# One DMA queue instead of two: the decay store and the Toeplitz rows behind the mixer's inputs, the expert weights behind them

## The chip, the cores and the metric

The kernel runs on all 8 cores of one Trainium2 chip. Each core takes one sequence of the batch (256 tokens by 256 features, f32) and holds its own copy of every weight; the cores never talk to each other. The metric is the device time in microseconds of the slowest core. Names used below: PE is TensorE, ACT is ScalarE, DVE is VectorE, POOL is GpSimd, and SP is SyncE, which here only waits and issues transfers. A "q" behind a name (SPq, ACTq) is an engine's sequencer.

## The reference, cut to what matters

Three sublayers, each followed by a layer norm:

```python
# 1. state-space mixer
xn = layernorm(x) * ln_g + ln_b
x_proj, z = split(xn @ W_in.T + b_in); z = silu(z)
dt = clip(exp(log_dt), 1e-4, 1);  log_A = log(clip(exp(-exp(A_log) * dt[:, None])))
B_proj = x_proj @ W_B.T * dt.mean()                 # (256 tokens, 16 states)
A_mean[t, s] = exp(t * log_A).mean(over features)   # (256, 16): the decay of each state
x_mean[t, s] = sum_{u <= t} A_mean[t - u, s] * B_proj[u, s]   # causal convolution
y = (x_mean @ W_C.T + D_skip * x_proj) * z
x1 = layernorm(x + y @ W_out.T + b_out + x)
# 2. mLSTM attention: q = x1, k = v = ctx; 8 heads; gates from [q, k, v]
x2 = layernorm(x1 + per_head_norm(attention) * norm_w)
# 3. shared expert (fc1, fc2, fc3) and six routed experts (top 2)
h_e = silu(x2 @ w1_e.T) * (x2 @ w3_e.T);  out = layernorm(x2 + sum_e ge_e * (h_e @ w2_e.T))
```

## The kernel before, in words

Every engine has a hand-written list of instructions and waits on semaphores; there is no planner. What stands in an engine's list runs in that order, so one late wait holds up all that stands behind it on the same engine.

**Transfers in.** SP issues them in the list at L282 to L298: the columns of small parameters (23 KB), x (256 KB), the input projection `win` (512 KB), the small weights `sw` (334 KB), a 2 KB pad of zeros that goes out to DRAM, the shared expert's weights `raw` 0 (768 KB), `wc` (128 KB), the broadcast rows `row` (259 KB), `wout` (256 KB), the context transposed `cx_t` (256 KB), the context `ctb` (256 KB), and `raw` 1, 2, 3 (768 KB each). `raw` has four slots; experts 4 to 6 are issued when POOL is done with the slot's former tenant. All of these are on SP's queue (q1 of the profile).

**The decay, by way of DRAM.** The convolution is done as matmuls with a Toeplitz matrix. The 256 x 16 decay means are computed by ACT, PE and DVE and copied to `decay_rows` (DVE L666). ACT stores them to a DRAM tensor `arev` (L444, 16 KB, with the pad behind it), waits for the landing, and then issues two loads `toep` (L459, 256 KB each) whose overlapping rows make the Toeplitz form: every partition reads 2 KB at an offset of 64 bytes from its neighbour. These three are on ACT's own queue (q10).

**The mixer.** PE turns x, projects it (L1040: x part and z part; L1060: B), DVE and ACT copy the B projection into shifted windows `xwin` (six copies each: L692, L467), PE runs 16 matmuls against `toep` (L1082), DVE reduces (L699, L702, L704), PE mixes (L1089 for the skip term, L1094 for a residual, L1100 with `wc`), DVE gates with z (L709), and PE projects out with `wout` (L1107). Then comes the layer norm of x1, tile by tile of 128 tokens: DVE statistics and `add_eps` (L618), the reciprocal root on POOL (`rsqrt(1, t)`, L339), DVE `normalise1` (L622), PE's turn of x1 (L1126), and ACT's `copy_q` (L483), with which the attention's gates begin.

**The expert weights.** Every weight is split in a high and a low part, for matmuls of higher precision from two rounded ones. ACT makes the high part (`expert_hi`, L453, a 128x512 copy for each of the three matrices of an expert), POOL the low part (`expert_lo`, L368, two 128x256 subtractions for each matrix). In POOL's list `expert_lo(0)` stands ahead of `rsqrt(1, 0)`, and one third of `expert_lo(1)` between `rsqrt(1, 0)` and `rsqrt(1, 1)`:

```python
            expert_lo(0)
            rsqrt(1, 0)
            expert_lo(1, (0,))
            rsqrt(1, 1)
```

In ACT's list, behind the projection of x, stand: the wait for the store's landing and the two Toeplitz issues, `expert_hi` of the first matrix of expert 0, the window copies, the two Silu copies of z (L471), the load of another function table (L473), the rest of `expert_hi(0)`, all of `expert_hi(1)`, the four masked copies of the context to `kbd` (L479), and `copy_q(0)`.

DVE sums the context for the mean of the values (`vsum`, `vmean`: L711, L713) right behind the gating with z, ahead of the layer norm of x1.

Of the kernel before, what the change touches and what calls it, by code (L numbers as in the profile page):

```python
# [16 lines left out]
ALU = mybir.AluOpType  # L17
ACT = mybir.ActivationFunctionType
X = mybir.AxisListType.X
# [53 lines left out]
def build(nc, x, ctx, ctx_t, cols, rows, smallw, win_t, wc_t, wout_t, moe_w, out):  # L73
# [156 lines left out]
    s_raw = [sem(f"loaded_expert{e}") for e in range(NE + 1)]  # L230
    s_pad, s_arev = sem("decay_pad_stored"), sem("decay_means_stored")
# [46 lines left out]
    with nc.Block() as block:  # L278

        @block.sync  # L280
        def _(sp):
            sp.dma_start(col[:], cols).then_inc(s_col, 16)  # L282
            sp.dma_start(x_tm[:], x.rearrange("(t p) d -> p t d", p=P)).then_inc(s_x, 16)
            sp.dma_start(win[:], win_t).then_inc(s_win, 16)
            sp.dma_start(sw[:], smallw).then_inc(s_sw, 16)
            sp.wait_ge(s_zpad, 1)
            sp.dma_start(arev[S:].rearrange("(i j) s -> i (j s)", i=NS), zpad[:]).then_inc(s_pad, 16)
            sp.dma_start(raw[:, 0], moe_w[0]).then_inc(s_raw[0], 16)
            sp.dma_start(wc[:], wc_t).then_inc(s_wc, 16)
            sp.dma_start(row[:], rows.partition_broadcast(P)).then_inc(s_row, 16)  # L290
            sp.dma_start(wout[:], wout_t).then_inc(s_wout, 16)
            sp.dma_start(cx_t[:], ctx_t.rearrange("(c p) n -> p c n", p=P)).then_inc(s_cxt, 16)
            sp.dma_start(ctb[:], ctx.rearrange("(t p) d -> p t d", p=P)).then_inc(s_ctb, 16)
            sp.dma_start(raw[:, 1], moe_w[1]).then_inc(s_raw[1], 16)
            for e in range(2, NE + 1):
                if e >= RAW_SLOTS:
                    sp.wait_ge(s_wl, lows(e - RAW_SLOTS, 0, 1, 2))
                sp.dma_start(raw[:, e % RAW_SLOTS], moe_w[e]).then_inc(s_raw[e], 16)  # L298
            ov = out.rearrange("(t p) d -> p t d", p=P)
            for t in range(T):  # L300
                sp.wait_ge(ln[3]["normed"], t + 1)
                sp.dma_start(ov[:, t, :], acc[:, t, :]).then_inc(s_store, 16)
            sp.wait_ge(s_store, 16 * T)
# [117 lines left out]
        def _(act):  # L421
# [21 lines left out]
            act.wait_ge(s_dmean, 1)  # L443
            act.dma_start(arev[0:S].rearrange("(i j) s -> i j s", j=PW), decay_rows[:]).then_inc(s_arev, 16)  # L444
# [4 lines left out]
            def expert_hi(e, parts=(0, 1, 2)):  # L449

                act.wait_ge(s_raw[e], 16)
                for m in parts:
                    sc.activation(wh[e][:, m], raw[:, e % RAW_SLOTS, m], ACT.Copy).then_inc(s_wh, 1)  # L453


            act.wait_ge(s_arev, 16)
            act.wait_ge(s_pad, 16)
            for i in range(2):
                act.dma_start(toep[:, i], bass.AP(arev.tensor, (1 - i) * P * NS, [[NS, P], [NS, BR], [1, NS]]))\  # L459
                    .then_inc(s_toep[i], 16)  # L460
            expert_hi(0, (0,))
# [12 lines left out]
            expert_hi(0, (1, 2))  # L474
            expert_hi(1)
# [74 lines left out]

            copy_q(0)
            act.wait_ge(s_fbias, 1)
            forget_exp(0)
            forget_ln(0)
            copy_q(1)
# [3 lines left out]
            forget_ln(1)  # L559
            decay(0)  # L560
# [45 lines left out]
        def _(dve):  # L606
# [103 lines left out]
            dve.wait_ge(s_ctb, 16)  # L710
            v.tensor_reduce(vsum[:], ctb[:].rearrange("p t (h d) -> p t h d", h=NH), X, ALU.add).then_inc(s_vs, 1)  # L711
            dve.wait_ge(s_vs, 1)
            v.tensor_scalar(vmean[:], vsum[:], 1.0 / DH, None, ALU.mult).then_inc(s_vm, 1)  # L713
# [191 lines left out]
            add_eps(1, 1)  # L905
            normalise1(1)
# [492 lines left out]
```

## Time and profile before

| | |
|---|---|
| runs (three) | 95.16, 96.76, 96.97 us; median 96.76 |
| profiled execution | 96.4 us |
| its span, slowest core (core 1) | 94.6 us |
| spans of the cores | 92.6 to 94.6 us |
| busy: PE, DVE, ACT, POOL | 76.6, 52.6, 44.5, 45.7 us |
| mean granted TensorE clock, core 1 | 0.946 |
| moved by the core's 16 DMA engines | 8.74 MB |
| chain that ended last, largest entries | `toep<-arev` 10%, PE L1242 8%, L1246 7%, L1243 7%, `arev<-decay_rows` 6% |

The span is the time from the first to the last instruction of the core; the profiled execution's time is 1.8 us more. "Busy" counts an engine's own work. The chain is followed back from the last instruction of the core through whatever released each step. An instruction group "x8" is eight instructions in a row; an f32 matmul of the source shows as two, since it is done in two passes. A transfer's "us to landing" runs from its issue to the last semaphore increment.

### The profile page before, as it was taken

Reading aid. Unit: us, or ns where it says so; the run is one execution under the profiler, and the core shown is the slowest. Engines: PE = TensorE matmul, PEld = TensorE weight load, DVE = VectorE, ACT = ScalarE, POOL = GpSimd, SP = SyncE. Lnnn points to the kernel's source line nnn. Section 1 sums busy time; section 2 is a strip of 40 time slices with the busy share of each in tenths; the row PEclk is TensorE's granted clock in tenths of the full one; section 3 lists DMA queues with packets and bytes.
Section 4 is the critical chain, followed back from the end, with each engine's and each line's share of the span. In section 5 each row is a group of like instructions: output and inputs, shape, how many; then the busy total and the mean of one; then the engine's idle time right before and its main releaser. Section 6 shows DMA issues by size and latency. Waiting matters only on the chain.

```text
span 94.6 us, 1598 instructions; the slowest of 8 cores (92.6 to 94.6 us)
## 1 busy us (share of the span) xinstructions
PE 76.6 (81%) x523; PEld 61.1 (65%) x523; DVE 52.6 (56%) x164; ACT 44.5 (47%) x102; POOL 45.7 (48%) x91
## 2 busy tenths in 40 slices
PE   4997990000599989799999999999999999999920
PEld 1372870000288869689987778888878898888610
DVE  3698554000043947788878378787585531333770
ACT  5392701999900015675399924137269323333200
POOL 5326541509200292599039097967949991000040
PEclk9999999965556999999999999999999999999999
DMA  0889999995180000008100000037000000000003
GB/s 10 153 246 298 319 354 332 327 274 220 32 291 23 10 3 0 0 0 288 48 0 7 0 0 0 7 36 273 23 0 0 0 0 3 7 0 0 0 0 111
DMA packets 3336, 8.74 MB, mean 92 GB/s; under 512 B 496, under 2 KB 1664, under 8 KB 3328
## 3 DMA queue, kind: packets, MB, share of 16 engines
q1 hardware_dynamic: 3008, 8.11, 27.2%
q10 hardware_dynamic: 320, 0.54, 1.9%
q8 instruction: 4, 0.07, 0.3%
q14 instruction: 4, 0.03, 0.1%
HBM read 8.36 MB, written 0.28 MB: 91 GB/s over the span
## 4 chain that ended last, share of the span: by engine, by line
PE 62%; DMA 19%; DVE 9%; ACT 3%; issue 2%; POOLq 1%; POOL 1%; ACTq 0%; DVEq 0%
DMA toep<-arev 10%; PE ps L1242 8%; PE ps L1246 7%; PE ps L1243 7%; DMA arev<-decay_rows 6%; PE ps L1142 4%; PE ps L1254 4%; PE ps L1172 3%; PE ps L1267 3%; PE ps L1158 3%; PE ps L1269 2%; PE ps L1268 2%; DMA col<-in_cols 2%; PE ps L1153 2%; PE ps L1089 2%
## 5 line engine op out<-in xcount | busy, mean ns | idle before, releaser
L368 POOL TENSOR_TENSOR wl<-raw,wh 128x256 fp32r<-128x256 f32 x42 | 30.2, 750 | 12.0 <-ACT wh L453 6.6
L339 POOL TENSOR_TENSOR rstd<-rstd,minus_half 128x1 f32<-128x1 f32 x8 | 4.4, 554 | 26.9 <-DVE rstd L618 26.8
L453 ACT ACTIVATE wh<-raw 128x512 fp32r<-128x512 f32 x21 | 12.2, 624 | 4.9 <-issue 4.9
L1242 PE MATMUL ps<-wh,xh 128*128 128x512 f32 x28 | 12.2, 435 | 0.0
L1243 PE MATMUL ps<-wl,xh 128*128 128x512 f32 x28 | 11.0, 394 | 0.0
L542 ACT ACTIVATE sil<-ps 128x256 f32<-128x256 f32 x14 | 5.4, 384 | 10.5 <-PE ps L1246 10.5
L1082 PE MATMUL ps<-toep,xwin 128*32 128x128 f32 x16 | 1.3, 418 | 10.4 <-DMA toep<-arev 10.4
L890 DVE SCALAR_TENSOR_TENSOR hbuf<-sil,ge,ps 128x256 f32<-128x256 f32 x12 | 5.7, 479 | 6.9 <-ACT sil L542 6.8
L548 ACT ACTIVATE hh<-ps 128x256 fp32r<-128x256 f32 x14 | 5.4, 384 | 8.1 <-PE ps L1254 8.1
L1246 PE MATMUL ps<-wh,xl 128*128 128x512 f32 x28 | 8.8, 395 | 0.0
L1267 PE MATMUL ps<-wh,hh 128*128 128x256 f32 x28 | 8.2, 294 | 0.1
L896 DVE TENSOR_TENSOR hl<-ps,hh 128x256 fp32r<-128x256 f32 x14 | 5.9, 421 | 3.6 <-ACT hh L548 3.5
L1268 PE MATMUL ps<-wh,hl 128*128 128x256 f32 x28 | 7.8, 280 | 0.0
L1269 PE MATMUL ps<-wl,hh 128*128 128x256 f32 x28 | 7.8, 280 | 0.0
L1082 PEld LDWEIGHTS ps<-toep,xwin 128*32 128x32 f32 x16 | 0.4, 139 | 11.2 <-issue 9.7
L1002 PE MATMUL ps<-still 128*128 128x512 bf16 x15 | 5.6, 530 | 1.3 <-DVE still L625 1.3
L1142 PE MATMUL ps<-q_t,kbd 128*128 128x128 f32 x48 | 6.4, 280 | 0.0
L699 DVE TENSOR_TENSOR xsel<-ps,state_mask 128x128 f32<-128x128 f32 x1 | 0.3, 292 | 10.8 <-PE ps L1082 10.8
L1242 PEld LDWEIGHTS ps<-wh,xh 128*128 128x128 f32 x28 | 5.3, 188 | 1.4 <-issue 0.5
L1246 PEld LDWEIGHTS ps<-wh,xl 128*128 128x128 f32 x28 | 5.3, 188 | 1.3
L1267 PEld LDWEIGHTS ps<-wh,hh 128*128 128x128 f32 x28 | 5.3, 188 | 1.0 <-issue 0.7
L1142 PEld LDWEIGHTS ps<-q_t,kbd 128*128 128x128 f32 x48 | 5.8, 192 | 0.3 <-DVE g L749 0.3
(191 smaller groups left out, 177.7 us busy)
## 6 DMA issues: line engine op xcount, KB each, us to landing
raw<-in_moe_w SPq DMA_DIRECT2D x7, 768.0 KB, 8.5
win<-in_win_t SPq DMA_DIRECT2D x1, 512.0 KB, 5.6
toep<-arev ACTq DMA_DIRECT2D x2, 256.0 KB, 9.1
sw<-in_smallw SPq DMA_DIRECT2D x1, 334.0 KB, 6.9
row<-in_rows SPq DMA_DIRECT2D x1, 259.0 KB, 9.1
x_tm<-in_x SPq DMA_DIRECT2D x1, 256.0 KB, 4.1
wout<-in_wout_t SPq DMA_DIRECT2D x1, 256.0 KB, 9.0
cx_t<-in_ctx_t SPq DMA_DIRECT2D x1, 256.0 KB, 9.8
```

Of the source, the lines that this page charges most:

```text
L368: ins = gp.tensor_tensor(wl[e][:, m, c], raw[:, e % RAW_SLOTS, m, c], wh[e][:, m, c].bitcast(F32), ALU.subtract)
L453: sc.activation(wh[e][:, m], raw[:, e % RAW_SLOTS, m], ACT.Copy).then_inc(s_wh, 1)
L890: ins = v.scalar_tensor_tensor(hbuf[:, i % 2, :], sil[:, i % 2, :], ge[:, t, e - 1:e], b, ALU.mult, ALU.mult)
L896: v.tensor_tensor(hl[:, i % 3], turned(HIDDEN, i % 2), hh[:, i % 3].bitcast(F32), ALU.subtract).then_inc(s_hl, 1)
L1002: te.matmul(ps[:, b, :], still[:, 0:P], still[:], start=True, stop=True)
L1142: last_ = te.matmul(ps[:, SCORES[u], i * P:(i + 1) * P], kbd[:, hg, hi_, k * P:(k + 1) * P], q_t[:, hg, t * P:(t + 1) * P], start=True, st ...
L1242: te.matmul(o, xh[:, c, tile], wh[e][:, 0:2, c, :], start=c == 0, stop=False)
L1243: te.matmul(o, xh[:, c, tile], wl[e][:, 0:2, c, :], start=False, stop=False)
L1246: last_ = te.matmul(o, xl[:, c, tile], wh[e][:, 0:2, c, :], start=False, stop=c == KC - 1)
L1267: te.matmul(o, hh[:, i % 3, f], wh[e][:, 2, f, :], start=False, stop=False)
L1268: te.matmul(o, hl[:, i % 3, f], wh[e][:, 2, f, :], start=False, stop=False)
L1269: last_ = te.matmul(o, hh[:, i % 3, f], wl[e][:, 2, f, :], start=False, stop=e == NE and f == KC - 1)
```

## The change

The store of the decay rows and the two Toeplitz loads leave ACT's queue and list. They go to SP's list, behind `row` and ahead of every expert weight; SP waits there for DVE's `decay_rows`, issues the store, waits for its landing and the pad's, and issues the two loads. Expert 0's weights leave their place ahead of `wc`, are cut into three transfers (one for each matrix, with a semaphore of its own), and go behind the Toeplitz loads. Behind them follow `wout`, `cx_t`, `raw` 1, `ctb`, `raw` 2 and 3: `raw` 1 and `ctb` have changed places.

On ACT, `expert_hi(0)` is made whole behind the table load. `expert_hi(1)` leaves its place ahead of `kbd` and is spread: its first matrix between `kbd` and `copy_q(0)`, the second between `forget_ln(0)` and `copy_q(1)`, the third between `forget_ln(1)` and `decay(0)`. On DVE, `vsum` and `vmean` go from behind the gating with z to between `add_eps(1, 1)` and `normalise1(1)`. POOL's and PE's lists are the same.

```diff
@@ block.sync
             sp.dma_start(arev[S:].rearrange("(i j) s -> i (j s)", i=NS), zpad[:]).then_inc(s_pad, 16)
-            sp.dma_start(raw[:, 0], moe_w[0]).then_inc(s_raw[0], 16)
             sp.dma_start(wc[:], wc_t).then_inc(s_wc, 16)
             sp.dma_start(row[:], rows.partition_broadcast(P)).then_inc(s_row, 16)
+
+            sp.wait_ge(s_dmean, 1)
+            sp.dma_start(arev[0:S].rearrange("(i j) s -> i j s", j=PW), decay_rows[:]).then_inc(s_arev, 16)
+            sp.wait_ge(s_arev, 16)
+            sp.wait_ge(s_pad, 16)
+            for i in range(2):
+                sp.dma_start(toep[:, i], bass.AP(arev.tensor, (1 - i) * P * NS, [[NS, P], [NS, BR], [1, NS]]))\
+                    .then_inc(s_toep[i], 16)
+            for m in range(3):
+                sp.dma_start(raw[:, 0, m], moe_w[0, :, m]).then_inc(s_raw0[m], 16)
             sp.dma_start(wout[:], wout_t).then_inc(s_wout, 16)
             sp.dma_start(cx_t[:], ctx_t.rearrange("(c p) n -> p c n", p=P)).then_inc(s_cxt, 16)
+            sp.dma_start(raw[:, 1], moe_w[1]).then_inc(s_raw[1], 16)
             sp.dma_start(ctb[:], ctx.rearrange("(t p) d -> p t d", p=P)).then_inc(s_ctb, 16)
-            sp.dma_start(raw[:, 1], moe_w[1]).then_inc(s_raw[1], 16)
@@ block.scalar
-            act.wait_ge(s_dmean, 1)
-            act.dma_start(arev[0:S].rearrange("(i j) s -> i j s", j=PW), decay_rows[:]).then_inc(s_arev, 16)
             sc.preload_act_table(ACT.Silu)
...
             def expert_hi(e, parts=(0, 1, 2)):
-                act.wait_ge(s_raw[e], 16)
                 for m in parts:
+                    act.wait_ge(s_raw[e] if e else s_raw0[m], 16)
                     sc.activation(wh[e][:, m], raw[:, e % RAW_SLOTS, m], ACT.Copy).then_inc(s_wh, 1)
-            act.wait_ge(s_arev, 16)
-            act.wait_ge(s_pad, 16)
-            for i in range(2):
-                act.dma_start(toep[:, i], bass.AP(arev.tensor, (1 - i) * P * NS, [[NS, P], [NS, BR], [1, NS]]))\
-                    .then_inc(s_toep[i], 16)
-            expert_hi(0, (0,))
...
             sc.preload_act_table_set("natural_log_exp_and_others")
-            expert_hi(0, (1, 2))
-            expert_hi(1)
+            expert_hi(0)
...
+            expert_hi(1, (0,))
             copy_q(0)
             act.wait_ge(s_fbias, 1)
             forget_exp(0)
             forget_ln(0)
+            expert_hi(1, (1,))
             copy_q(1)
             gate_hi(0)
             max_hi(0)
             forget_exp(1)
             forget_ln(1)
+            expert_hi(1, (2,))
             decay(0)
@@ block.vector
-            dve.wait_ge(s_ctb, 16)
-            v.tensor_reduce(vsum[:], ctb[:].rearrange("p t (h d) -> p t h d", h=NH), X, ALU.add).then_inc(s_vs, 1)
-            dve.wait_ge(s_vs, 1)
-            v.tensor_scalar(vmean[:], vsum[:], 1.0 / DH, None, ALU.mult).then_inc(s_vm, 1)
...
             add_eps(1, 1)
+            dve.wait_ge(s_ctb, 16)
+            v.tensor_reduce(vsum[:], ctb[:].rearrange("p t (h d) -> p t h d", h=NH), X, ALU.add).then_inc(s_vs, 1)
+            dve.wait_ge(s_vs, 1)
+            v.tensor_scalar(vmean[:], vsum[:], 1.0 / DH, None, ALU.mult).then_inc(s_vm, 1)
             normalise1(1)
```

## Rows read from the trace of the kernel before

**Rows 1.** Chain of waits: start us, us, what

```profile
9.10 6.02 DMA arev<-decay_rows
...
15.52 9.76 DMA toep<-arev
...
25.98 2.01 PE ps L1089 x4
...
30.71 1.73 PE ps L1107 x8
```

**Rows 2.** Cores' spans and clocks, the slowest and one of the fastest

```profile
core 1: 94.6 us, clock 0.946
core 2: 92.7 us, clock 0.940
```

**Rows 3.** Timeline of POOL, core 2: start, us, instruction, idle before and releaser

```profile
30.50 0.55 POOL L339 TENSOR_TENSOR rstd<-rstd,minus_half 128x1 f32<-128x1 f32 x1 [6.38 <-DVE rstd L618]
```

**Rows 4.** Timeline of POOL, core 1

```profile
21.46 2.78 POOL L368 TENSOR_TENSOR wl<-raw,wh 128x256 fp32r<-128x256 f32 x4 [3.20 <-ACT wh L453]
32.52 0.55 POOL L339 TENSOR_TENSOR rstd<-rstd,minus_half 128x1 f32<-128x1 f32 x1 [8.28 <-DVE rstd L618]
...
34.41 0.56 POOL L339 TENSOR_TENSOR rstd<-rstd,minus_half 128x1 f32<-128x1 f32 x1
...
90.14 0.56 POOL L339 TENSOR_TENSOR rstd<-rstd,minus_half 128x1 f32<-128x1 f32 x1 [11.68 <-DVE rstd L618]
```

**Rows 5.** Timeline of SP's issues

```profile
2.21 0.43 SPq L285 DMA_DIRECT2D sw<-in_smallw  x1
...
6.89 1.05 SPq L294 DMA_DIRECT2D raw<-in_moe_w  x1
```

**Rows 6.** DMA issues of the page: KB each, median us to landing

```profile
sw<-in_smallw SPq DMA_DIRECT2D x1, 334.0 KB, 6.9
...
out_x<-acc SPq DMA_DIRECT2D x2, 128.0 KB, 1.7
```

**Rows 7.** Line L294, expert 1's load: from issue to landing

```profile
DMA to landing us min/median/max: 12.1/12.1/12.1
```

**Rows 8.** Line L298, loads of experts 2 to 6: from issue to landing

```profile
DMA to landing us min/median/max: 4.1/5.2/16.4
```

**Rows 9.** Stretches: length, busy us by engine, granted clock, DMA share, GB/s

```profile
12.00:15.50 3.50, 2.26 (x12) 1.70 (x12) 2.19 (x8) 0.00 (x0) 1.21 (x4) 1.00 1.05 349
...
22.60:25.30 2.70, 0.65 (x8) 0.23 (x8) 0.00 (x0) 2.70 (x6) 1.64 (x3) 0.50 0.12 47
```

**Rows 10.** Timeline of PE

```profile
9.57 1.96 PE L1040 MATMUL ps<-xt,win 128*128 128x256 f32 x8 [0.32 <-DVE xt L670]
...
12.72 1.54 PE L1040 MATMUL ps<-xt,win 128*128 128x256 f32 x6
```

**Rows 11.** Timeline of DVE

```profile
12.96 1.60 DVE L692 TENSOR_SCALAR xwin<-ps,dt_mean 64x32 f32<-64x32 f32 x6 [0.91 <-PE ps L1060]
...
26.69 0.42 DVE L704 TENSOR_TENSOR xe<-xm,block_mask 128x256 f32<-128x256 f32 x1
...
30.66 0.68 DVE L711 TENSOR_REDUCE vsum<-ctb 128x16 f32<-128x512 f32 x1
...
32.29 0.15 DVE L618 TENSOR_SCALAR rstd<-mv 128x1 f32<-128x1 f32 x1
```

**Rows 12.** Timeline of ACT

```profile
16.81 1.77 ACT L467 ACTIVATE xwin<-ps,dt_mean 64x32 f32<-64x32 f32 x6
...
19.46 1.28 ACT L473 ACT_TABLE_LOAD   x1
20.75 2.71 ACT L453 ACTIVATE wh<-raw 128x512 fp32r<-128x512 f32 x5
23.37 2.54 ACT L479 ACTIVATE kbd<-cx_t,head_mean 128x512 f32<-128x512 f32 x4
34.43 0.38 ACT L483 ACTIVATE q_t<-ps 128x256 f32<-128x256 f32 x1 [8.52 <-PE ps L1126]
```

More of the change, by code:

```diff
@@ L230, in build @@
     s_raw = [sem(f"loaded_expert{e}") for e in range(NE + 1)]
+    s_raw0 = [s_raw[0]] + [sem(f"loaded_expert0_part{m}") for m in (1, 2)]
     s_pad, s_arev = sem("decay_pad_stored"), sem("decay_means_stored")
```

## The prediction

> **What bounds the kernel now.** I read the chain of waits first. From 9.10 us it is not an engine that works: the store of the decay rows takes 6.02 us to land, the Toeplitz loads behind it 9.76 us, and then the chain goes on through PE, from L1089 at 25.98 to the out projection at 30.71 and on to the end [rows 1]. The page has some 16 us of these two transfers in the chain, for 16 KB and 512 KB.
>
> The second thing to see is that everything behind the layer norm of x1 is one rigid block. `rsqrt(1, 0)` starts at 32.52 on core 1, whose span is 94.6: 62.1 us to the end. On core 2 it starts at 30.50 of 92.7: 62.2 us [rows 2 to 4]. The cores differ in their front part alone. I call the start of `rsqrt(1, 0)` R; the span is R + 62.1 as long as nothing behind R is late. POOL, which carries the low parts there, sits idle for 11.68 us ahead of its last norm [rows 4], so a block that starts earlier does not at once run into POOL.
>
> So the question is what R becomes: a race between the convolution's chain (PE, DVE) and POOL, where `expert_lo(0)` stands ahead of `rsqrt(1, 0)`.
>
> **When transfers land after the change.** Now `sw` lands at 2.21 + 6.9 = 9.1, `raw` 1 at 6.89 + 12.1 = 19.0 [rows 5 to 7]. Between these landings lie `raw` 0, `wc`, `row`, `wout`, `cx_t`, `ctb` and `raw` 1: 768+128+259+256+256+256+768 = 2691 KB in 9.9 us, 272 KB a microsecond. A full stretch shows 349 GB/s, or 341 KB/us [rows 9]. I take 300.
> - `wc` and `row` (387 KB) behind `sw`: 1.3 us, to 10.4.
> - The store is issued at 9.1 as now, since its source is unchanged. A store in an empty queue lands in 1.7 us (the output's [rows 6]), so not before 10.8; as it was, among the bulk loads, it takes 6.02, to 15.1 [rows 1]. It now has only 1.3 us of loads in front, so I take a value near the first end: 11.3.
> - The Toeplitz pair, 512 KB in a drained queue: between 1.7 us for 128 KB and 4.1 us for 768 KB [rows 6, 8], in proportion 3.2, to 14.5. The upper end is the present 9.76 [rows 1].
> - Behind them at 300 KB/us: the three parts of `raw` 0 at 15.4, 16.2, 17.1, `wout` 17.9, `cx_t` 18.8, `raw` 1 21.3, `ctb` 22.2. `raw` 2 and 3 follow by 27.4. Expert 2 is first converted at 41.2 now, some 30 after, so these wait unseen. SP's list is held while it waits twice, which costs the bulk loads about 3 us; that is in these times.
>
> The Trainium skill, DMA: Bandwidth & Descriptors, "Issuing engines are not separate DMA queues", holds that transfers issued by different engines run on the same 16 DMA engines and interleave; by that rule a queue of one's own buys nothing but issue time, and merging the queues costs nothing either. The 6.02 us for 16 KB on a queue of its own agrees. By that rule alone, with the same bytes in front, the time would stay at 96.8; the sum above rests on fewer bytes in front.
>
> **The convolution's chain.** Both engines can start on the windows at 12.96 [rows 11]; ACT's six take 1.77 [rows 12], to 14.73, and ACT no longer has a transfer to wait for. With `toep` at 14.5, PE starts at 14.8. The 16 matmuls are at most twice 0.65 us now, at half clock; I put 0.9: done at C = 15.7, where now it is 25.97.
>
> PE ends its projections at 14.26 [rows 10], so its idle gap is about half a microsecond instead of nine. In the present gap the granted clock fell from 1.00 to 0.50 (2.4 to 1.2 GHz [rows 9]): four matmuls of L1089 take 2.01 us [rows 1], eight of the same 128x256 shape before the gap 1.96 [rows 10]. At full clock L1089 is 1.0 us. From C to the out projection now takes 30.71 - 25.97 = 4.74 us. After: DVE has `xe` at C + 1.14 (27.11 - 25.97 [rows 11], not a matter of PE's clock), PE has done L1089 and a residual (0.43) at C + 1.4, `wc` takes two times 0.48, the gating and a residual half a microsecond more: C + 2.85, so 18.55. `wout` is there (17.9) by 0.6 us. `add_eps(1, 0)` ends at 32.44, 1.73 behind L1107's start [rows 1, 11]: 20.3 after. If POOL were free, R would be 20.3.
>
> **POOL.** ACT: windows to 14.73, two z copies (0.84, the time between the groups at 16.81 + 1.77 and 19.46) to 15.6, the table load 1.28 to 16.9 [rows 12]. Then `expert_hi(0)`, 0.54 a piece (2.71 for five), 16.9 to 18.5; its parts have landed. POOL follows from 17.45 with six subtractions at 2.78/4 = 0.70 us [rows 4]: 4.2 us, done at 21.6. So R = 21.6, set by POOL and not by the convolution, which is 1.3 us ahead. That is the price of a cover gone: today `expert_lo(0)` is done at 24.24, in the Toeplitz wait.
>
> **Behind R.** `copy_q(0)` comes 34.43 - 32.52 = 1.9 later [rows 4, 12], at 23.5. ACT's work ahead of it: `kbd` from 18.8 (`cx_t`) for 2.54 to 21.3, then the first third of `expert_hi(1)`, which waits for `raw` 1 (21.3), to 21.9: 1.6 us to spare. POOL's third of `expert_lo(1)` runs 22.15 to 23.55 and `rsqrt(1, 1)` at R + 1.9, as now. `vsum` waits for `ctb` (22.2) and runs 22.85 to 23.7 (0.68 and 0.17), behind `add_eps(1, 1)` and ahead of `normalise1(1)`, which can't start before 24.1: nothing. The second and third piece of `expert_hi(1)` (0.6 each) go into ACT's gaps around `copy_q(1)` and before `decay(0)`: what they touch is late by 0.3 at most; I take 0.1. Everything else is the same list.
>
> **The sum.** R goes from 32.52 to 21.6: -10.9; +0.1. Core 1 was slowest because its front was slow; after, some other core will be later than this typical front, for which I add 0.3. Span 94.6 - 10.5 = 84.1. The profiled execution is 1.8 above its span: 96.4 becomes 85.9. The median of the runs shown is 0.4 above the profiled one, and I put half of that: **86.1 us**, 11% less than 96.76.
>
> **Rivals.**
> A. *As worked out.* R is 21.2 to 22.8 on the slowest core; 85.2 to 87.2. Chance 0.62.
>
> B. *The store stays slow.* It lands near 15.1 in whatever queue. For it: 16 KB took 6.02 us although it had a queue of its own. Against: the output's stores land in 1.7 [rows 6], and the loads in front end at 10.4. Then `toep` is at 18.3, `raw` 0 in parts at 19.2, 20.0, 20.9, POOL does its last two subtractions when the third part is converted: R = 19.7 + 4.2 = 23.9 to 24.4, and `raw` 1 comes at 25.1, the first third of `expert_hi(1)` ends at 25.7, level with `copy_q(0)`. 96.1 - 8.4 = 88.3 to 89. Chance 0.18. The Trainium skill, DMA: Bandwidth & Descriptors, "Where the ~2 µs actually goes", says that a transfer's last increment waits until the target memory confirms the write, and that this can be surprisingly long when the target is HBM. That rule speaks for B; no row here separates the receipt from the queueing.
>
> C. *The bulk loads behind come late.* At 272 KB/us or less, or with an engine of the sixteen that lags (the stretch 22.60 to 25.30 moved only 47 GB/s while `toep` was still not complete [rows 9]), `raw` 1 lands at 23 instead of 21.3, `copy_q(0)` waits for it till 24, and `rsqrt(1, 1)` comes 1.4 us behind that: 87 to 88. Chance 0.15.
>
> D. *The Toeplitz loads are slow in themselves*, with overlapping reads of one small piece of DRAM: 9.76 again, to 21.1; all of `raw` 0 by 23.6, POOL done near 27: 91.5. With a slow store as well, `toep` at 24.9 and R near 31, 95.3: within 2% of now. Against: three quarters of the wait ran beside 300 GB/s of other loads. Chances 0.02 and 0.01.
>
> E. *Slower than before.* The mechanism is SP's held list: expert 0 is not issued until the store has landed, and `rsqrt(1, 0)` stands behind `expert_lo(0)` on POOL. It needs `raw` 0's last part about R - 3.5: to pass R = 34.4 (2% slower) it must land at 31, 14 us later than I forecast. Today the whole of both transfers takes 15.8 us, so this asks for more than today's worst in an emptier queue. 99 us; chance 0.01. That the change does nothing, because other work hides the transfers, is excluded: DVE and PE stood idle for 9 us and more.
>
> **Range and chances.** 84.9 to 88.9: from A's lower end less a disturbance of 0.3 (POOL's 4.2 us behind the table load leaves no way much below) up through C and most of B. A measurement here tells 2% from no change. Faster by more: A, B, C and D's first half, 0.98 with the 0.01 that the cases leave over; within: 0.01; slower: 0.01.
>
> **What will show it.** In the profile after: the store lands by 11.0 to 11.8, `toep` by 14 to 15; PE's gap after 14.26 under 1.5 us and the granted clock at 1.00 throughout 15 to 30; `expert_lo(0)` ends near 21.6 with `rsqrt(1, 0)` right behind it and no DVE wait ahead of it; `raw` 1 lands by 21.9; the span less R is 62.1 to 62.4. It is wrong if the store or `toep` keeps its length (B, D), if ACT's first third of `expert_hi(1)` ends behind `rsqrt(1, 0)` by over 1 us (C), or if the block behind R grows.

## The result, and the profile after

| | before | changed |
|---|---|---|
| runs beside each other | 95.16, 96.03, 96.76, 96.97 us | 87.88, 88.06, 88.14, 88.95 us |
| median | 96.4 | 88.1 |
| profiled execution, its span | 96.4, 94.6 | 88.95, 87.2 |
| spans of its cores | 92.6 to 94.6 | 83.2 to 87.2, median 85.35 |

The ratio is 0.923, with a 95% interval of 0.911 to 0.936. In two later sets of runs, on two chips, the same kernel came to 0.915 (0.910 to 0.920) and 0.916 (0.911 to 0.921). Some executions ran slower, with a lower granted clock on some cores: medians count all executions, ratios leave those out (0.923 rests on 95.16 and 96.03 of the kernel before, and experiment 5 has none left), and a profile of one of them is read for its waits and landings, not for its time.

So the change takes off 8.3 us by the medians. I had forecast 86.1 from 96.76, 10.7 us less, and missed by 2.0. The 88.1 lies inside my range of 84.9 to 88.9, in its upper part. Taken as shares of 96.76 the range is 0.877 to 0.919: 0.915 and 0.916 lie inside, the first ratio, 0.923, just above.

The cores of the profiled execution, with span and granted clock (core 0 is the slowest, core 5 near the middle):

```profile
core 0: 87.2 us, clock 0.989
core 1: 83.2 us, clock 0.997
...
core 5: 85.7 us, clock 1.000
```

The slowest core is where the page is taken from, but it is not the typical one, so both are needed. First core 5, as a timeline (start, length, engine, line, operation, count, idle before it and what ended that):

```profile
14.53 0.64 PE L1086 MATMUL ps<-toep,xwin 128*32 128x128 f32 x16 [0.56 <-DVE xwin L696]
15.10 1.13 PE L1093 MATMUL ps<-xp_t,skip_diag 128*128 128x256 f32 x4
...
16.70 1.23 ACT L461 ACTIVATE wh<-raw 128x512 fp32r<-128x512 f32 x2
17.41 4.15 POOL L378 TENSOR_TENSOR wl<-raw,wh 128x256 fp32r<-128x256 f32 x6 [4.45 <-ACT wh L461]
...
19.25 1.99 PE L1111 MATMUL ps<-wout,ybuf 128*128 128x256 f32 x8 [1.27 <-DMA wout<-in_wout_t]
20.64 2.56 ACT L480 ACTIVATE kbd<-cx_t,head_mean 128x512 f32<-128x512 f32 x4 [1.56 <-DMA cx_t<-in_ctx_t]
21.51 0.56 POOL L349 TENSOR_TENSOR rstd<-rstd,minus_half 128x1 f32<-128x1 f32 x1
23.84 0.63 ACT L461 ACTIVATE wh<-raw 128x512 fp32r<-128x512 f32 x1 [0.64 <-DMA raw<-in_moe_w]
24.37 0.36 ACT L484 ACTIVATE q_t<-ps 128x256 f32<-128x256 f32 x1
24.54 1.41 POOL L378 TENSOR_TENSOR wl<-raw,wh 128x256 fp32r<-128x256 f32 x2 [2.47 <-ACT wh L461]
24.90 0.69 DVE L907 TENSOR_REDUCE vsum<-ctb 128x16 f32<-128x512 f32 x1 [2.19 <-DMA ctb<-in_ctx]
...
25.91 0.57 POOL L349 TENSOR_TENSOR rstd<-rstd,minus_half 128x1 f32<-128x1 f32 x1
...
27.59 0.38 ACT L484 ACTIVATE q_t<-ps 128x256 f32<-128x256 f32 x1 [0.80 <-PE ps L1130]
```

The first half is what the change was forecast to give. The convolution starts at 14.53, held by the windows and not by `toep`; L1093 takes 1.13 us at full clock for what took 2.01 in [rows 1]; `rsqrt(1, 0)` starts at 21.51, right behind `expert_lo(0)`, where it started at 30.4 to 32.5 before [rows 3, 4]. That is 9.3 us on core 5 and 8.7 to 11.2 on seven of the eight. On core 0, the slowest, it starts at 24.61, 6.5 us earlier than before.

The second half gives 2 of them back. Four instructions in a row wait for a landing: L1111 for `wout`, `kbd` for `cx_t`, the first third of `expert_hi(1)` for `raw`, `vsum` for `ctb`. Behind the third stands POOL's third of `expert_lo(1)` (24.54), behind that `rsqrt(1, 1)` (25.91), behind that `copy_q(1)` (27.59). The chain of waits says it for core 5 (start, length, what):

```profile
13.52 10.30 DMA raw<-in_moe_w
...
23.84 0.64 ACT wh L461
...
24.54 1.41 POOL wl L378 x2
25.95 0.53 POOL rstd L349
```

The milestone to count by is therefore `copy_q(1)`, not `rsqrt(1, 0)`. From `copy_q(1)` to the end it is 57.9 to 58.1 us on all eight cores, before and after. From `rsqrt(1, 0)` it was 62.1 to 62.2 before and is 61.9 to 64.2 now (median 63.2): 4.2 us lay between the two milestones before, 6.1 lie there on core 5.

Last, the stretches of core 5 (length, busy of PE, PEld, DVE, ACT, POOL, granted clock, DMA share, GB/s), the hole of the transfers during the store's round trip, and what came behind it:

```profile
9.30:11.30 2.00, 1.98 (x10) 1.65 (x11) 0.97 (x5) 1.65 (x2) 0.94 (x4) 1.00 0.05 11
13.70:18.00 4.30, 3.72 (x30) 2.52 (x28) 2.98 (x9) 4.03 (x8) 0.59 (x1) 1.00 0.88 237
18.00:20.90 2.90, 1.65 (x8) 1.47 (x9) 0.46 (x3) 0.89 (x2) 2.90 (x6) 1.00 0.98 328
20.90:23.80 2.90, 2.30 (x16) 1.60 (x14) 1.54 (x6) 2.30 (x4) 1.17 (x2) 1.00 0.97 299
```

### The profile page after: what moved, and what is told of

Read it like the earlier page. It is cut to its first block, busy times and chain, and to the rows that moved or that the text cites. A ratio compares the mean times of both kernels' runs of the same rounds, so it can differ in the third digit from the quotient of the medians.

```text
span 87.2 us, 1599 instructions; the slowest of 8 cores (83.2 to 87.2 us)
## 1 busy us (share of the span) xinstructions
PE 77.6 (89%) x522; PEld 61.4 (70%) x523; DVE 53.2 (61%) x164; ACT 44.7 (51%) x102; POOL 45.6 (52%) x91
## 3 DMA queue, kind: packets, MB, share of 16 engines
q1 hardware_dynamic: 3616, 8.65, 32.5%
## 4 chain that ended last, share of the span: by engine, by line
PE 60%; DMA 14%; DVE 7%; ACT 6%; SPq 3%; POOL 3%; issue 3%; POOLq 1%; DVEq 0%
DMA cx_t<-in_ctx_t 9%; PE ps L1246 8%; PE ps L1250 8%; PE ps L1247 7%; PE ps L1146 5%; PE ps L1258 4%; DMA col<-in_cols 3%; PE ps L1176 3%; PE ps L1271 3%; ACT kbd L480 3%; PE ps L1162 3%; PE ps L1273 3%; PE ps L1272 3%; PE ps L1015 2%; PE ps L1157 2%
## 5 line engine op out<-in xcount | busy, mean ns | idle before, releaser
L378 POOL TENSOR_TENSOR wl<-raw,wh 128x256 fp32r<-128x256 f32 x42 | 30.2, 750 | 12.6 <-ACT wh L461 7.8
L461 ACT ACTIVATE wh<-raw 128x512 fp32r<-128x512 f32 x21 | 12.6, 625 | 0.4 <-DMA raw<-in_moe_w 0.2
L1247 PEld LDWEIGHTS ps<-wl,xh 128*128 128x128 f32 x28 | 5.3, 189 | 0.7
L1258 PE MATMUL ps<-ident,hbuf 128*128 128x128 f32 x28 | 5.5, 277 | 0.3 <-DVE hbuf L888 0.2
L1272 PEld LDWEIGHTS ps<-wh,hl 128*128 128x128 f32 x28 | 5.3, 189 | 0.3
```

The lines of the kernel that those rows point to most:

```text
L378: ins = gp.tensor_tensor(wl[e][:, m, c], raw[:, e % RAW_SLOTS, m, c], wh[e][:, m, c].bitcast(F32), ALU.subtract)
L1247: te.matmul(o, xh[:, c, tile], wl[e][:, 0:2, c, :], start=False, stop=False)
L1258: last_ = te.transpose(turned(HIDDEN, i % 2)[:, f, :], hbuf[:, i % 2, f * P:(f + 1) * P], ident[:])
L1272: te.matmul(o, hl[:, i % 3, f], wh[e][:, 2, f, :], start=False, stop=False)
```

## The experiments

Below, "typical" is the median over the cores of the profiled execution, and ratios are to the kernel before on the same chip. Experiments 2 to 4 ran beside the changed kernel's 0.915, experiments 7, 9 and the second half of 8 beside its 0.916; on the chip of experiments 5, 6, 10 and the first half of 8 the changed kernel itself was not run. Lines in brackets and "..." in the code stand for what is left out.

**1. The changed kernel, twice more.** The base of the others, on two chips.

> The changed kernel once more, unchanged, as the measure for the other kernels beside it. In its first profile copy_q(1) starts 57.9 to 58.1 us before the end of the span on every core, as it did in the kernel before (36.70 of 94.6), while rsqrt(1, 0) to the end grew from 62.1 to 61.9..64.2. Theory L (late loads): expert 1's weights land at 23 to 24 and not at 21.3, ACT's first third of expert_hi(1) waits for them, POOL's third of expert_lo(1) behind it, and rsqrt(1, 1) and copy_q(1) behind that: copy_q(1) at 26 to 28. Rival P (a bound behind R): the block behind copy_q(1) is longer than 58.2. Time 88.0 to 88.6 by both.

> The changed kernel again, as the measure on the same chip for the three beside it. 88.0 to 88.9 by every theory.

Measured: 88.79 us (0.915), a little above the 88.0 to 88.6 expected, and 88.41 us (0.916). `copy_q(1)` to the end of the span was 57.9 to 58.2 us on all 16 cores. Expert 1 landed at 20.9 to 25.3 (median 23.4) in the profile of the section on the result, and at 22.4 to 25.2 here on the first of the two chips. Rival P falls: nothing behind `copy_q(1)` has grown. That the lists in front are late is seen; that raw 1 alone makes them late is not, as experiment 7 shows.

**2. Expert 0 in one transfer.** ACT waits for the whole of it.

```diff
-            for m in range(3):
-                sp.dma_start(raw[:, 0, m], moe_w[0, :, m]).then_inc(s_raw0[m], 16)
+            sp.dma_start(raw[:, 0], moe_w[0]).then_inc(s_raw[0], 16)
```

> The changed kernel with expert 0's weights in one transfer (runs of 6 KB a partition) instead of three (2 KB). Theory D (small runs): the loads behind toep move at 150 to 220 GB/s from 13 to 17 us because they are cut in 2 KB pieces; whole, raw 0 to cx_t move at 300, raw 1 lands 1.5 us earlier, and the time falls by 1 to 1.5 us. Rival H (the eight cores restart together and share the memory): the rate stays what it is, raw 1 lands within 0.5 us of where it does now; ACT starts on expert 0 up to 1 us later, which is not on the path, so the time stays within 0.4 us.

Measured: 90.8 us, 0.934 (0.928 to 0.940), 1.8 us slower by the ratios. Theory D falls: raw 1 landed at 22.8 to 26.3, no earlier. Of H the rate holds (252 GB/s from 13.2 to 18.0 on core 5, where the changed kernel had 227 and 255 in two profiles), but not its last part: I had taken ACT's start on expert 0 to be off the path. Here it starts at 19.23 on core 5:

```profile
19.23 1.67 ACT L460 ACTIVATE wh<-raw 128x512 fp32r<-128x512 f32 x3 [2.26 <-DMA raw<-in_moe_w]
19.94 4.17 POOL L377 TENSOR_TENSOR wl<-raw,wh 128x256 fp32r<-128x256 f32 x6 [6.61 <-ACT wh L460]
...
24.07 0.55 POOL L348 TENSOR_TENSOR rstd<-rstd,minus_half 128x1 f32<-128x1 f32 x1
```

`rsqrt(1, 0)` moves from 21.5 to 24.1 with it. Cutting expert 0 in three is thus worth 1.8 us of the change, since POOL's six subtractions can begin with the first third.

**3. POOL's third of `expert_lo(1)` behind `rsqrt(1, 1)`.**

```diff
             rsqrt(1, 0)
-            expert_lo(1, (0,))
             rsqrt(1, 1)
             ... (the centring of the values, vc)
+            expert_lo(1, (0,))
             pool.wait_ge(s_ml, 1)
```

> The changed kernel with POOL's first third of expert_lo(1) behind rsqrt(1, 1) and the centring of the values, instead of between the two roots. Theory L: rsqrt(1, 1) no longer waits for raw 1 and starts right behind rsqrt(1, 0), but normalise1(1) then waits for the next late load, ctb, whose sum now stands ahead of it on DVE: vmean ends at 26 on a typical core, where normalise1(1) now starts at 26.5; the time falls by 0.3 to 0.8 us. If ctb were not late as well, normalise1(1) would start 2.5 us earlier and the time fall by 1.2, down to what copy_q(0) allows (it still stands behind expert_hi(1)'s first third). Rival P: nothing.

Measured: 88.77 us, 0.918 (0.913 to 0.923), beside 88.79: nothing, which is what rival P had expected; theory L had 0.3 to 0.8 us. `rsqrt(1, 1)` starts 1.3 us behind `rsqrt(1, 0)`, as meant. But the next late load takes its place, and this is theory L's account. Core 4, DVE:

```profile
25.38 0.69 DVE L907 TENSOR_REDUCE vsum<-ctb 128x16 f32<-128x512 f32 x1 [2.75 <-DMA ctb<-in_ctx]
26.09 0.17 DVE L909 TENSOR_SCALAR vmean<-vsum 128x16 f32<-128x16 f32 x1
26.18 0.54 DVE L626 TENSOR_SCALAR x<-ps,mv,rstd 128x256 f32<-128x256 f32 x1
```

`rstd` was there at 23.3 and `normalise1(1)` starts at 26.18. What little is gained is lost behind: from `copy_q(1)` to the end it is 58.6 us instead of 58.0, as POOL does that third later.

**4. Everything that waits for expert 1 and the context taken from ahead of the norm.**

```diff
             # POOL
             rsqrt(1, 0)
+            rsqrt(1, 1)
             expert_lo(1, (0,))
-            rsqrt(1, 1)
             # ACT, the new order
+            copy_q(0) ... forget_ln(0); expert_hi(1, (0,)); copy_q(1)
+            ... forget_ln(1); expert_hi(1, (1,)); decay(0); decay(1); exp_max(0); expert_hi(1, (2,))
             # DVE
             max_log(0)
+            ... (vsum and vmean)
```

> The changed kernel with everything that waits for raw 1 and ctb taken from ahead of the layer norm of x1 and of copy_q: expert_hi(1)'s first third behind forget_ln(0), the second ahead of decay(0), the third behind exp_max(0), vsum and vmean behind max_log(0), expert_lo(1)'s third behind rsqrt(1, 1). Theory L: copy_q(0) is bound by R + 1.9 and by kbd (cx_t), at 23.2 to 23.6 on a typical core instead of 24.4, copy_q(1) at 25.7 instead of 27.5; the time falls by 1.2 to 2.2 us, to 86.2 to 87.2, which is about the forecast of 86.1. Rival P: nothing, or up to 1 us more because vsum and the third piece now stand in the attention's own lists.

Measured: 89.07 us, 0.913 (0.908 to 0.919): no difference. On core 4 of its profile `copy_q(1)` came at 25.39, 2.35 us behind `copy_q(0)` (3.2 in the changed kernel), but from there to the end it took 58.9 to 59.0 us on every core instead of 58.0: `vsum` and the third piece stand in the attention's own lists. The wait is gone and its price, which rival P had named, is paid elsewhere. The gain that theory L forecast is seen on core 4 and shown nowhere else. This profile is of an execution of 91.91 us; on five of its cores the granted clock was 0.50 for some 3 us or more between 18 and 25, on core 1 right behind a wait of PE for `wout` of 1.9 us.

**5. Two queues with the new order.**

```diff
             # SP: no store, no toep
+            sp.wait_ge(s_arev, 16)
             (raw 0 in thirds, wout, cx_t, raw 1, ctb, raw 2, 3)
             # ACT: store behind s_dmean, toep behind s_arev, as in the kernel before
```

> The changed kernel, but the store and the Toeplitz loads are issued by ACT on its own queue again, while SP holds the bulk loads back until the store has landed. Theory O (order of bytes): what counts is what is in front, not the queue; the store lands in 1.4 to 1.7 us as in the changed kernel, expert 0's loads start together with toep and share the engines with it, so toep lands up to 1 us later and raw 0 up to 1 us earlier; time within 0.7 us of the changed kernel's. Rival Q (the queue itself): a second queue is slow or fast in its own right; the store takes 3 us or more again, and the time goes back by 2 us or more.

Measured: there is no ratio; the four executions took 90.74 to 97.45 us, and from the profiled one (92.19 us) I take only the landings. The store landed in 1.4 to 1.5 us: the queue itself is not slow, and rival Q falls for the store. But `toep`, issued 0.2 us behind expert 0's first part, needed 7.2 us on core 5 (5.8 and 8.6 for its halves) instead of 2.8, and 4.7 to 7.6 over the cores. Theory O, which allowed it 1 us more, falls for `toep`. What each theory said of the time stays open. So it does matter here whether the Toeplitz loads stand ahead of the bulk loads on one queue or beside them on another.

**6. The hole filled.** `wout` and `cx_t`, 512 KB, leave their place behind `raw` 0 and move while the store is on its way.

```diff
             sp.dma_start(arev[0:S]..., decay_rows[:]).then_inc(s_arev, 16)
+            sp.dma_start(wout[:], ...);  sp.dma_start(cx_t[:], ...)
             sp.wait_ge(s_arev, 16)
```

> The changed kernel with wout and cx_t issued between the store and the wait for its landing, so that they move in the two microseconds in which the DMA engines now stand idle. Theory L (late loads set the end): the store lands up to 0.3 us later, toep up to 0.6 later, which costs nothing by itself (windows are ready at 14.5); wout and cx_t land by 12.5, raw 1 by 22 to 22.5 instead of 23.8, and with it copy_q(1) comes 1.2 to 1.8 us earlier: 87.0 to 87.6 where the changed kernel has 88.8. Rival S (the start sets the end: the slowest core is slow by its first 10 us): a fuller queue behind the store makes it land later, and the time stays or grows by up to 1 us.

Measured: 91.23 us, 0.946 (0.941 to 0.951), 3 us slower than the changed kernel's 0.915 and 0.916. The store landed in 1.4 us as before; `wout` landed 3.0 and `cx_t` 4.9 us after issue. But the `toep` pair behind them took 6.5 us on core 5 instead of 2.8 (6.5 to 7.5 over the cores), where I had allowed 0.6 more. PE, core 5:

```profile
16.37 0.42 PE L1086 MATMUL ps<-toep,xwin 128*32 128x128 f32 x8 [2.36 <-DMA toep<-arev]
17.91 0.66 PE L1086 MATMUL ps<-toep,xwin 128*32 128x128 f32 x8 [1.11 <-DMA toep<-arev]
18.49 2.08 PE L1093 MATMUL ps<-xp_t,skip_diag 128*128 128x256 f32 x4
...
23.77 1.98 PE L1111 MATMUL ps<-wout,ybuf 128*128 128x256 f32 x8
```

PE stood idle from 14.0 but for 0.4 us, and the granted clock fell to 0.50 from 18 to 24 on five of the eight cores: L1093 is back at 2.08 us, and from it to L1111 it takes 5.3 us instead of 4.15 (of which 1.3 was the wait for `wout`). `wout` and `cx_t` landed by 14.8 on every core, some 7 us earlier; `raw` 1, which I had expected at 22 to 22.5, came at 22.8 to 24.5 and so hardly moved, but nothing waited for it any more: `rsqrt(1, 1)` and `copy_q(1)` followed `rsqrt(1, 0)` by 1.9 and 4.2 to 4.3 us. The time is set by `rsqrt(1, 0)`, at 25.84 on core 5 instead of 21.51: the Toeplitz path has so little left to spare that 3 us more on it cost the whole.

**7. Expert 1 in thirds, the context behind the first.** ACT waits for each third by itself.

```diff
-            sp.dma_start(raw[:, 1], moe_w[1]).then_inc(s_raw[1], 16)
-            sp.dma_start(ctb[:], ...)
+            sp.dma_start(raw[:, 1, 0], moe_w[1, :, 0]).then_inc(s_raw1[0], 16)
+            sp.dma_start(ctb[:], ...)
+            for m in (1, 2): sp.dma_start(raw[:, 1, m], moe_w[1, :, m]).then_inc(s_raw1[m], 16)
```

> The changed kernel with expert 1's weights in three transfers too, and the context ctb between the first and the second: ACT's first third of expert_hi(1) waits for 256 KB instead of 768, and vsum for 512 KB less. Theory L (the late landing of raw 1 holds rsqrt(1, 1) and copy_q(1)): the first part lands 1.5 to 2 us earlier than raw 1 did, copy_q(1) comes at 25.8 to 26.3 on a typical core instead of 27.2, and the time falls by 0.8 to 1.4 us. Rival S (the slowest core is slow by its first 10 us and by the clock, not by raw 1): within 0.4 us of the changed kernel.

Measured: 87.85 us, 0.9156 (0.912 to 0.920), beside 88.41 and 0.916: no difference that can be told, as rival S had it and not theory L. The first third landed at 20.5 to 22.6 (median 21.7), 1.7 us earlier than raw 1. Yet the typical `copy_q(1)` moved by 0.3 us only. Core 5 says why:

```profile
21.54 2.56 ACT L483 ACTIVATE kbd<-cx_t,head_mean 128x512 f32<-128x512 f32 x4 [2.17 <-DMA cx_t<-in_ctx_t]
...
24.01 0.61 ACT L464 ACTIVATE wh<-raw 128x512 fp32r<-128x512 f32 x1
24.70 1.41 POOL L381 TENSOR_TENSOR wl<-raw,wh 128x256 fp32r<-128x256 f32 x2 [2.53 <-ACT wh L464]
```

The piece no longer waits for a landing; it waits for `kbd`, which waits for `cx_t`. Two late loads stood one behind the other, nearly level, and taking away one shows the other.

**8. Expert 0 in front of `wc` again, in thirds** (moved there from behind `toep`, 768 KB more ahead of the store), on two chips.

```diff
+            for m in range(3):
+                sp.dma_start(raw[:, 0, m], moe_w[0, :, m]).then_inc(s_raw0[m], 16)
             sp.dma_start(wc[:], wc_t).then_inc(s_wc, 16)
```

> The changed kernel with expert 0's three parts back in front of wc (768 KB more ahead of the store), all else as changed. Theory O: the store, issued at 8.9, lands only when the loads in front of it have: at 13.2 to 13.7 instead of 10.3; toep at 16 to 16.5, and the convolution starts 1.7 us later. But the DMA engines have no hole, expert 0 is there early and raw 1 lands at 22 to 23. Theory L then expects copy_q(1) no later than in the changed kernel: 87.8 to 89. Rival T (the store's round trip is what the change gained by): each us that the store lands later comes back in the time, so 90.5 to 92.

> Expert 0's three parts in front of wc once more, now on the same chip as the changed kernel. Its first runs stood at 0.908 of the kernel before, the changed kernel's at 0.915 and 0.923, on other chips. By theory O the store lands at 12.6 instead of 10.3, but windows are ready only at 14.6, and the hole in the transfers is gone: 0.2 to 1 us faster than the changed kernel. If the earlier difference was the chip's, none.

Measured: 88.06 us, 0.908 (0.903 to 0.912), and 87.22 us, 0.910 (0.906 to 0.915); the changed kernel beside the second had 88.41 and 0.916. The executions that the second ratio counts took 86.89 to 87.80 us, the changed kernel's 87.42 to 88.41. It is the better one by about 0.6 us, at the edge of what the intervals can tell. Rival T falls: on core 5 of the first profile the store landed 3.5 us after issue instead of 1.4, at 12.6. `toep` still met a drained queue and took 3.2 us. PE, core 5:

```profile
15.73 0.43 PE L1086 MATMUL ps<-toep,xwin 128*32 128x128 f32 x8 [1.51 <-DMA toep<-arev]
16.48 0.43 PE L1086 MATMUL ps<-toep,xwin 128*32 128x128 f32 x8 [0.33 <-DMA toep<-arev]
...
20.10 1.94 PE L1111 MATMUL ps<-wout,ybuf 128*128 128x256 f32 x8
```

The convolution does wait here and is done 1.7 us later than in the changed kernel. Most of that is covered: the changed kernel's L1111 then waited 1.3 us for `wout`, and this one's does not (`wout` landed at 18.1 instead of 19.2). POOL's `expert_lo(0)` ends at 21.9, 0.3 us later. `rsqrt(1, 0)` comes at 22.13 instead of 21.51, and the late loads behind it a little earlier (`raw` 1 at 22.1 to 23.5, median 23.0 instead of 23.4).

**9. Both together**, the changes of 7 and 8.

> Both together: expert 0 in front of wc in three parts, expert 1 in three parts with the context behind the first. Theory L: copy_q(1) at R + 4.2, R at 21.5 to 22.5, so 25.8 to 26.5 on all cores: 86.4 to 87.3. Rival S: no better than the better one of the two.

Measured: 87.37 us, 0.911 (0.907 to 0.916). The typical core did go on: spans 83.5 to 85.5, median 84.1, `copy_q(1)` at 25.6 to 26.5 on six cores. That is 1.2 us less than the changed kernel's 85.35, and near the 83.8 of the forecast. But the slowest core was 85.5 and the time no better than in 8, as rival S had it. That core's store was issued at 9.21, as on several others, so it was not its start. PE, core 2:

```profile
16.62 0.43 PE L1089 MATMUL ps<-toep,xwin 128*32 128x128 f32 x8 [0.87 <-DMA toep<-arev]
16.97 2.06 PE L1096 MATMUL ps<-xp_t,skip_diag 128*128 128x256 f32 x4
...
21.35 1.95 PE L1114 MATMUL ps<-wout,ybuf 128*128 128x256 f32 x8
```

PE had stood idle from 14.33 to 16.62 but for 0.43 us, waiting for `toep`. The granted clock was 0.50 from 17 to 20, on this core alone, and the out projection, L1114 in this kernel, began at 21.35, on the others at 18.2 to 19.7.

**10. The changed lists alone**, in the kernel before: its two queues and its order of transfers, ACT's and DVE's lists as changed.

> The kernel before with the changed lists of ACT and DVE alone (expert_hi(0) whole behind the table load, expert_hi(1) in thirds around copy_q, vsum between add_eps(1, 1) and normalise1(1)), and both queues and the order of the transfers as before. Both theories: everything behind the Toeplitz wait is as it was, the loads have landed long before; expert_lo(0) still fits in the wait. 96.3 to 97.2, no change. If it gained or lost 1 us, the lists would hold a part of the change's effect.

Measured: 96.05 us, 0.9975 (0.992 to 1.003). By themselves the lists give nothing. What the new transfers would give with the old lists was not run.

**11. A late store, in three kernels:** the kernel before (where ACT waits), the changed kernel, and that of experiment 8 (where SP waits). The store waits for ACT's copy of the projected x as well, so that it is issued at about 11.2 us and not at about 9.

```diff
+            wait_ge(s_xpa, 1)
             wait_ge(s_dmean, 1)
             dma_start(arev[0:S]..., decay_rows[:]).then_inc(s_arev, 16)
```

> The kernel before with the store of the decay rows issued behind ACT's copy of the projected x, at about 11.3 us instead of 9.1. Theory V (the old queue hid a late start): its landing is set by the bulk loads beside it, which it must share engines with anyway; it lands up to 1.5 us later, the Toeplitz loads with it up to 1 us, and the time grows by 0 to 1 us. Rival W (every store passes through): +2.1 us, 98.3 or more where the kernel before has 96.

> The changed kernel with SP waiting for ACT's copy of the projected x too, ahead of the store: it is issued at about 11 us instead of 8.8, and with it toep and every load behind it. Theory V: all late loads move by 2.1 us, so the time grows by 2 to 2.5 us to 90 to 91. Rival W expects the same here. If it grew by under 1 us, the start of a core would not be what makes the slowest one slow.

> The kernel with expert 0 in front of wc, with the same wait ahead of the store. Here the loads in front of the store end at 12.2 to 12.6 either way. Theory V: it lands 0.3 to 0.8 us later than without the wait and the time grows by 0.3 to 1 us, to 88. Rival W: 2 us more, 89.5.

Measured: kernel before 95.63 us, 0.999 (0.995 to 1.003): nothing. Changed kernel 89.89 us, 0.937 (0.933 to 0.942), against its 0.916: 2.1 us more, all of it. With expert 0 in front 89.1 us, 0.920 (0.908 to 0.932), against 0.910: 0.9 more, resting on two executions, with an interval that reaches from nothing to 2. The times are as theory V had them, though not by the step that I gave for the kernel before. The chain of that kernel's core 1:

```profile
11.22 6.03 DMA arev<-decay_rows
...
17.27 5.55 DMA toep<-arev
```

The store lands 2.1 us later, in full. It is the Toeplitz loads that take it up: 5.55 us instead of 9.76 [rows 1], and they land at 22.8. With the store on time `toep` landed at 22.9 to 25.3 over the cores, with the late store at 22.4 to 23.4, and in both the bulk loads went on until 22 to 23 (205 to 225 GB/s in that microsecond on cores 1 and 5 of the one, 176 to 213 of the other, under 45 in the next). So in the old order `toep` was complete about when the bulk loads were through, whenever it had been issued. That these set its landing is my reading; no run took them away.

## Why the prediction was right or wrong, point by point

- **The mechanism, right on the typical core.** The store of 16 KB takes 1.4 us instead of 6.02, `toep` 2.7 to 4.5 instead of 7.6 to 9.2 (mean of the pair, by core), and R came at 21.1 to 22.6 on seven cores of eight. Case A had 21.2 to 22.8 for the slowest core, though, and that one, core 0, had 24.61. Case B did not come: with only `wc` and `row` in front the store landed in 1.4 us on every core of the changed kernel's three profiles, and in 2.8 to 3.8 with expert 0 in front (experiments 8 and 9). The Trainium skill, DMA: Bandwidth & Descriptors, "Where the ~2 µs actually goes", warns of a long delay before the last increment when the write's target is HBM. In these traces receipt and transfer together are within the 1.4.
- **The clock, right.** The gap of PE ahead of the convolution went from nine microseconds to 0.56 on core 5, and the granted clock stayed at 1.00 from 15 to 30 us on all cores of the first profile.
- **POOL as the setter of R, right,** and the price of that cover: `expert_lo(0)` ended at 21.56 on core 5 (forecast 21.6). On core 0 `rsqrt(1, 0)` stood right behind it too, but POOL could start only at 20.50.
- **"Behind them at 300 KB/us", the step that failed.** I let the landings follow each other at the mean rate: `cx_t` at 18.8, `raw` 1 at 21.3, `ctb` at 22.2. Core 5 had 20.6, 23.8 and 24.8, although its `toep` landed at 13.7 and not 14.5. From there to raw 1 it is 2048 KB in 10.1 us, 203 KB/us. A part of that is rate: 237 GB/s from 13.7 to 18.0 on core 5, where core 1 had 318 in the same stretch, and core 1's raw 1 landed at 20.9. The larger part is that a landing is not a mean: from 13.7 to 23.8 core 5 moved 4.3 x 237 + 2.9 x 328 + 2.9 x 299 = 2.84 MB, which is 0.74 MB more than the 2.10 MB up to raw 1. Transfers queued behind raw 1 had moved that much when its last piece landed. Between `sw` and `raw` 1 in the kernel before such a lag would have stood at both ends and cancelled; behind a drained queue it stands only at the far end. That engines of the sixteen run apart is my reading of this sum; no run measured one engine alone. It costs the typical core most of what the forecast missed there: from R to the end it took 63.2 us where I had 62.2. In experiment 9, where these loads come earlier, the typical span is 84.1.
- **The cost of it was priced, as case C, and given 0.15.** C said: raw 1 at 23, `copy_q(0)` at 24, `rsqrt(1, 1)` 1.4 us behind, 87 to 88. Core 5 had 23.8, 24.4 and 25.9, and ACT's first third of `expert_hi(1)` ended at 24.5, 3 us behind `rsqrt(1, 0)`, which was my sign for C; 88.1 came out. What I missed in C is that `cx_t` alone does the same (experiment 7).
- **The spread of the cores, 0.3 in the sum, mis-sized.** The typical span was 85.0 to 85.6 in the four executions for a forecast 83.8, and the slowest core was 1.9 above it in the profiled one, 0.8 to 1.3 in the others. On core 0 of the first profile x and the small columns landed 1.2 and 0.9 us later than on core 5, PE's first matmuls took one and a half times as long (2.99 us instead of 1.97 for the first eight of L1044, with a granted clock of 1.00 in both), and the store was issued at 10.74 and not 8.85:

```profile
10.74 1.43 DMA arev<-decay_rows
...
14.99 8.02 DMA cx_t<-in_ctx_t
...
23.04 2.56 ACT kbd L480 x4
```

  Its `toep` then took 4.5 us instead of 2.8, and `wout` landed 7.9 us after issue instead of 6.6; the other cores' bulk loads were under way by then, which may be why. Its R came 3.0 us after the forecast and its way from R to the end was 62.6 us, only 0.4 more than forecast: on the slowest core the late start was nearly the whole of the miss, and the late landings little. The slowest core in the first profile of experiment 1 was alike (store at 10.20, R at 24.68, 62.7 us from there). I had written that core 1 "was slowest because its front was slow" and stopped there; its store was issued at 9.10, core 2's at 9.08, and what set it back was the landing of `toep`, at 25.3 instead of 24.0. The old order hid a late store and the new one passes it on in full: 0.0 and 2.1 us for the same delay (experiment 11). A longer wait of PE, with the half clock behind it, can make a slowest core as well (experiment 9). 1.4 us on the typical core and some 0.8 more of spread, less the 0.2 that I had added toward the median, make the 2.0 by which the forecast was low.
- **"An upper end 9.76" for toep (case D)** was argued away by "three quarters of the wait ran beside 300 GB/s of other loads". That was right, and stronger than I used it: 512 KB in front cost it 3.7 us (experiment 6), not the 1.7 that they take at 300 KB/us.
- **A slip in case B.** 96.1 less 8.4 is 87.7 and not 88.3. Worked out as in the sum, its R of 23.9 to 24.4 gives 88.4 to 88.9, so the bounds of the case stand.

## What to carry to other kernels

A round trip through DRAM on the critical path wants the DMA engines to itself: hold the bulk loads until it is issued, put in front only what has drained by the time its readers can use it (expert 0 in experiment 8, which drained 2 us behind the store's issue and was needed early), and don't fill the hole behind it. Then read, for every load that was held, which instruction waits for it last and what stands behind that instruction on its engine; in this kernel landings behind a fresh start came 2 to 3 us later than the mean rate gave. And a path that waited for a slow transfer hid every small lateness ahead of it: once it is fast, the slowest core's start largely sets the time, so judge such a change by the slowest core and the typical one separately.

## What the runs showed that I had not expected

- Company slows the Toeplitz loads far more than its bytes: 2.8 us with a drained queue in front, 6.5 with 512 KB directly in front on the same queue, 7.2 beside the bulk loads on another, 8.9 in the full stream of the kernel before (core 5 of four kernels). Their small pieces all come from 18 KB of DRAM; whether that is the cause was not tried.
- In the old order they did not land later when issued later: issued at 15.5 they landed at 25.3, issued at 17.3 at 22.8, on core 1 of two kernels.
- Cutting one load in three, at the same bytes, gave 1.8 us where its reader sat on the path (experiment 2), and nothing where another late load stood level with it (experiment 7).
- The granted clock stood at 1.00 from 15 to 30 us on all cores in the changed kernel's first profile, and it fell to 0.50 for up to 6 us on seven cores of experiment 2 and all eight of experiment 6. On core 5 of experiment 6 PE had waited 2.4 and 1.1 us for `toep` just before, where the changed kernel's gap is 0.56. A wait here costs its length and then the half clock behind it.
